# Every second expert's second layer as three f16 products, one decay buffer fewer, and the first item's states summed by TensorE

## The chip, the cores and the metric

The kernel runs on one core of a Trainium2 chip. The core has TensorE (PE in the profile; PEld is its weight load), VectorE (DVE), ScalarE (ACT), GpSimd (POOL) and SyncE (SP), each with a queue of its own that it works off in order. They share an on-chip memory (SBUF) and the accumulators that TensorE writes (PSUM). The metric is the device time of one execution in microseconds.

## The reference, cut to what matters

Eight items of 384 rows (256 token rows, 128 text rows) of 256 features pass three stages:

```python
h = _L0_tok_ref(x, ...)                       # exp(q,k,v) token mixing, 256 rows
h = concatenate([h, txt], axis=1)             # 384 rows
h = h + _L0_attn_ref(_layernorm(h), ...)      # Mamba: 512 channels, 16 states
h = h + _L0_ffn_ref(_layernorm(h), ...)       # 2 rounds of 8 experts

# Mamba, per row t, for each of the 16 states s
h = h * exp(d * A[s]) + (d * u) * b[s];  y = y + h * c[s]

# one round of the experts
hid = silu(einsum('td,efd->tef', x, w1))      # 256 -> 512, "up"
y = einsum('tef,edf->ted', hid, w2)           # 512 -> 256, "down"
z = z + einsum('ted,te->td', y, combine)      # 1 of 2 in each of the best 2 of 4 groups
```

`combine` comes from two softmaxes and a top-k; all 8 experts are computed for all rows.

## The kernel before

Each item goes through token mixing (`project`, `mix`, `tok_kv`, `tok_y`, ... up to `tok_x2`), the Mamba stage and the feed-forward stage. Each engine's order is a table written out by hand: `START` for the first periods, then `PERIOD` once per item. A name such as `up.9.1--` is a unit with its indices and the item it belongs to, counted back from the period. `order(engine)` reads them off. So while TensorE works on the experts of one item, VectorE scans the states of the next, and token mixing of the one after that is woven in. The engines meet through semaphores only.

The Mamba stage has 16 states. `cast.s` (TensorE) spreads row b over 128 partitions in bank 2 of `MP`; `db.s.half` (VectorE) multiplies it with `DU` into banks 0 and 1; `decay.s` (ScalarE) makes `DA`, in one of `DAS` = 3 buffers; `scan.s.half` (VectorE) makes the states in one of three buffers `ST`; `c_times.s` (GpSimd) multiplies them by c; `sum.s` (GpSimd's DMA queue) adds them in memory to `Y`. Each `sum` waits for the one before, and `scan.s` for the sum that frees its buffer. The last state is added by `finish` (VectorE).

The feed-forward stage has 16 experts per item (8 in 2 rounds), of two halves each: `up.n.half` makes `HP` from weights `W1` and rows `ZNT`, both split into an f16 high and low part, in three products (high x high, high x low, low x high), 12 matmuls of 384 columns per 2 blocks of 128 hidden units. `silu.n.fb` (ScalarE) writes `HH`, f32. `down.n.tb` makes one 128-row block of `YP` in 4 f32 products of 256 columns. `add.n.tb` (VectorE) adds it, weighted by `COMB`, to `Z`. `shift`, `lg_exp` and `weigh` make `COMB` for a round.

`W1` is loaded in pieces through `STAGE` (over `HH`), its maximum taken (`w1_max`), scaled to a power of two (`w1_top`, `w1_scale`), loaded again and split (`w1_split` on ScalarE, `w1_low` on GpSimd). `W2` is loaded whole. In token mixing everything passes through bank 3 of `MP`; `widen_x` and `delta` take banks 2 and 3 by turns.

## Time and profile before

| | us |
|---|---|
| median of 3 runs | 1779.06 (1773.75 to 1779.28) |
| profiled execution | 1776.71 |
| its span, first to last instruction | 1774.6 |
| TensorE busy | 1558.6 (88%) |
| VectorE busy | 1342.1 (76%) |
| ScalarE busy | 1084.5 (61%) |
| GpSimd busy | 612.7 (35%) |
| stores of items 0 to 7 issued at | 456.3, 652.6, 847.4, 1044.2, 1239.6, 1434.5, 1619.1, 1771.6 |

Item 0's first `up` starts at 254.43 us. The shares are means over parts that differ: a head in which only item 0 is on its way to the experts, a steady part, and a tail in which item 7's experts run alone. "Busy" is the time in which an engine has at least one instruction under way. An f32 product appears as two matmul records in the trace, an f16 product as one.

### The profile page before, as it was taken

The numbers are of one execution on the slowest core, as the hardware profiler recorded it, in microseconds if no ns is written. First come the engines' busy times: TensorE is split into PE (matmuls) and PEld (weight loads), VectorE is DVE, ScalarE is ACT, GpSimd is POOL, SyncE is SP. The second block draws the span as 40 slices with busy tenths as digits, with TensorE's granted clock in tenths as the row PEclk, the third lists the DMA queues.
The fourth block names the chain that finished last, engine by engine and source line by source line (L and its number), as shares of the span: only waits on it lengthen the run. The fifth ranks groups of instructions, "written<-read, shape, count | busy, mean of one in ns | idle before, by whom it ended". The sixth has DMA issues, their size and how long they took to land. (4 is left out here: it accounts for less than half of the span.)

```text
span 1774.6 us, 22039 instructions
## 1 busy us (share of the span) xinstructions
PE 1558.6 (88%) x7792; PEld 1110.3 (63%) x7792; DVE 1342.1 (76%) x2090; ACT 1084.5 (61%) x1673; POOL 612.7 (35%) x357
## 2 busy tenths in 40 slices
PE   4544279999999999999998999999999999889989
PEld 2212047766776667666776667666776677667767
DVE  3588868898689978998789878998789878773121
ACT  1493239873896559763996479754987387633232
POOL 0356503552155404551255305540355215430000
PEclk8665579999999999999999999999999999999999
DMA  8236502642154504551254405550354316440000
GB/s 303 85 75 133 124 15 56 132 98 63 32 123 88 107 20 94 116 107 33 54 121 90 85 20 112 118 109 20 68 115 90 63 33 131 97 89 10 1 1 10
DMA packets 45706, 143.70 MB, mean 81 GB/s; under 512 B 5642, under 2 KB 26636, under 8 KB 45340
## 3 DMA queue, kind: packets, MB, share of 16 engines
q0 software_dynamic: 17280, 94.38, 26.7%
q1 hardware_dynamic: 28316, 47.91, 9.2%
q8 instruction: 62, 1.02, 0.2%
q14 instruction: 48, 0.39, 0.1%
HBM read 44.36 MB, written 3.54 MB: 27 GB/s over the span
## 5 line engine op out<-in xcount | busy, mean ns | idle before, releaser
L416 PE MATMUL YP<-W,HH 128*128 128x256 f32 x3072 | 715.2, 380 | 0.0
L416 PEld LDWEIGHTS YP<-W,HH 128*128 128x128 f32 x3072 | 574.8, 190 | 98.1 <-issue 10.1
L1025 POOL TENSOR_TENSOR ST<-ST,CB 128x1536 f32<-128x1536 f32 x120 | 415.9, 3466 | 588.7 <-DVE ST L854 583.6
L416 PE MATMUL HP<-ZNT,W 128*128 128x384 f16 x3072 | 551.8, 331 | 19.9 <-DVE ZNT L908 15.4
L854 DVE TENSOR_TENSOR_SCAN ST<-DA,MP 128x768 f32<-128x768 f32 x256 | 448.5, 1752 | 24.6 <-DMA U<-ST 3.8
L676 ACT ACTIVATE HH<-HP,UNSCALE 128x384 f32<-128x384 f32 x512 | 285.4, 578 | 288.4 <-PE HP L416 286.4
L416 PEld LDWEIGHTS HP<-ZNT,W 128*128 128x128 f16 x3072 | 301.2, 99 | 240.0 <-DVE ZNT L908 19.4
L658 ACT ACTIVATE DA<-DEL,CHAN 128x383 f32<-128x383 f32 x512 | 270.4, 602 | 55.8 <-DVE ST L854 54.9
L972 DVE SCALAR_TENSOR_TENSOR Z<-YP,COMB,Z 128x256 f32<-128x256 f32 x384 | 167.2, 476 | 142.1 <-PE YP L416 139.4
L844 DVE TENSOR_TENSOR MP<-DU,MP 128x768 f32<-128x768 f32 x256 | 245.4, 959 | 22.9 <-PE MP L416 7.7
L676 ACT ACT_TABLE_LOAD x128 | 164.2, 1283 | 11.8 <-PE YP L416 9.6
L1035 POOL DMA_DIRECT2D U<-ST x120 | 106.6, 888 | 112.0 <-DMA U<-ST 93.5
L416 PE MATMUL MP<-X2T,WIN 128*128 128x384 f32 x256 | 105.4, 545 | 22.1 <-DVE MP L844 9.2
L658 ACT ACT_TABLE_LOAD x78 | 100.1, 1283 | 1.4
L416 PE MATMUL MP<-BC,PICK 128*128 128x384 bf16 x128 | 44.6, 349 | 62.6 <-DVE MP L844 62.5
L416 PEld LDWEIGHTS MP<-X2T,WIN 128*128 128x128 f32 x256 | 50.5, 210 | 56.6 <-issue 28.4
L611 ACT ACTIVATE ST<-MP,CHAN 128x384 f32<-128x384 f32 x32 | 21.5, 671 | 82.1 <-PE MP L416 57.8
L516 PE MATMUL MP<-WOUT,SZ 128*128 128x256 f32 x192 | 50.8, 411 | 22.1 <-DVE SZ L867 20.8
L783 DVE SCALAR_TENSOR_TENSOR ST<-MP,CHAN,ST 128x383 f32<-128x383 f32 (+2 forms) x96 | 58.2, 612 | 10.9 <-ACT ST L611 8.6
L416 PEld LDWEIGHTS MP<-BC,PICK 128*128 128x128 bf16 x128 | 12.8, 100 | 83.3 <-DVE MP L844 78.1
L516 PEld LDWEIGHTS MP<-WOUT,SZ 128*128 128x128 f32 x192 | 37.3, 205 | 31.1 <-DVE SZ L867 24.2
L1038 POOL TENSOR_TENSOR VE<-MV_B,EPS 128x3 f32<-128x3 f32 x8 | 1.5, 183 | 151.0 <-DVE MV_B L872 151.0
(154 smaller groups left out, 1186.9 us busy)
## 6 DMA issues: line engine op xcount, KB each, us to landing
U<-ST POOLq DMA_DIRECT2D x120, 768.0 KB, 6.4
CB<-rows_c SPq DMA_DIRECT2D x128, 192.0 KB, 3.2
...
```

Of the source, the lines that this page charges most:

```text
L416: return nc.tensor.matmul(out_, lhsT, rhs, start=(k == 0), stop=(k == n - 1))
L516: nc.tensor.matmul(mamba_out(tb), SZ[:, m, own], WOUT[:, m, :], start=(m == 0), stop=False)
L611: a.activation(CONV[:, m, :], MP[:, WIDE[m], 0:T], ACT.Identity, bias=CHAN[:, m, C_CONVB:C_CONVB + 1], scale=CHAN[:, m, TAPS - 1:TAPS]).th ...
L658: ins = a.activation(DA[:, n % DAS, m, 1:], DEL[:, m, 1:], ACT.Exp, scale=CHAN[:, m, C_A + s:C_A + s + 1])
L676: a.activation(HH[:, n % 2, fb, :], HP[:, fb % 2, 0:T], ACT.Silu, scale=UNSCALE[:, 0:1]).then_inc(silued, 1)
L783: ins = v.scalar_tensor_tensor(out=CONV[:, m, j:], in0=xin[:, 0:T - j], scalar=CHAN[:, m, TAPS - 1 - j:TAPS - j], in1=CONV[:, m, j:], op0= ...
L844: v.tensor_tensor(DB.rearrange("p (m t) -> p m t", m=HM), DU[:, own, :], MP[:, 2, 0:T].unsqueeze(1).to_broadcast([P, HM, T]), ALU.mult).th ...
L854: v.tensor_tensor_scan(wide(ST[:, s % RING, own, :]), wide(DA[:, n % DAS, own, :]), DB, 0.0, ALU.mult, ALU.add).then_inc(scanned, 1)
L972: v.scalar_tensor_tensor(out=z[:, tb, :], in0=y_out(c), scalar=COMB[:, n // E, tb, n % E:n % E + 1], in1=z[:, tb, :], op0=ALU.mult, op1=AL ...
L1025: g.tensor_tensor(ST[:, s % RING], ST[:, s % RING], CB[:, n % CBS, :].unsqueeze(1).to_broadcast([P, M, T]), ALU.mult).then_inc(hc_made, 1)
L1035: g.dma_start(Y[:, :, :], ST[:, s % RING], accum_op=ALU.add).then_inc(y_summed, 16)
L1038: g.tensor_tensor(VE3[:, :], MV_B[:, 0, :, 1], EPS[:, 0:TB], ALU.add).then_inc(eps3, 1)
```

## The change

**Second layer.** For even n, `silu` writes f32 to a new buffer `HF`; `hi.n.half` (ScalarE) writes the scaled f16 high part to `HS` (over half of `HH`); `h_scale.n.half` (VectorE) scales `HF` in place; `low_h.n.half` (GpSimd) writes the f16 low part. `down` then has 12 f16 products of 256 columns per block where it has 4 f32 ones. Odd n stay as they are. The even experts' `W2` is loaded through `STAGE`, scaled and split as `W1` is (`w2_max`, `w2_top`, `w2_scale`, `w2_split`, `w2_low`); the odd experts' is loaded by `w2_plain`. The scale is taken out in `weigh`, which is also written with fewer instructions.

**Buffers.** `DAS` is 2; the mask moves to `Z`.

**First item.** Token mixing, `widen_x` and `delta` of item 0 use six PSUM banks. Its states are added up by TensorE (`y_add`, identity weights, into four banks) instead of `sum`. Tokens are loaded before mask and bias; `ew_exp` is a unit in ScalarE's order.

**Order.** All tables are new; the steady part begins one period earlier (`FIRST` 3 to 2).

```diff
-DAS = 3
+DAS = 2
...
-FIRST = 3
+FIRST = 2
...
+        FREE = [MP[:, 3, :], HP[:, 0, :], HP[:, 1, :], YP[:, 0, :], YP[:, 1, :], MP[:, 2, :]]
+        HALF_SUM = [HP[:, :, 0:T], YP[:, :, 0:T]]
+        Y_SUM = [HP[:, 0, 0:T], HP[:, 1, 0:T], YP[:, 0, 0:T], YP[:, 1, 0:T]]
...
+        def pj(i, r):
+
+            return FREE[r if i == 0 else 0]
...
+                elif stage == "y_add":
+                    n, = k
+                    if n:
+                        pe.wait_ge(hc_made, n)
+                    else:
+                        pe.wait_ge(weights_in, ALL_LATER)
+                        pe.wait_ge(y_started, M)
+                    for m in range(M):
+                        mm = matmul(Y_SUM[m], IDENT[:, :], ST[:, (n - 1) % RING, m, :] if n else Y[:, m, :], n, S)
+                    mm.then_inc(y_in_psum, 1)
...
-                    pe.wait_ge(silued, FB * (NX * i + n + 1))
+                    if n % 2:
...
+                        pe.wait_ge(silued, FB * (NX * i + n + 1))
+                    else:
+                        if c == 0:
+                            pe.wait_ge(w2_lowed, E // 2)
+                        pe.wait_ge(low_made, NX * i + n + 2)
...
                     for fb in range(FB):
-                        mm = matmul(y_out(c), HH[:, n % 2, fb, tb * P:(tb + 1) * P], W2[:, n % E, fb, :], fb, FB)
+                        if n % 2:
+                            mm = matmul(y_out(c), HH[:, 1, fb, tb * P:(tb + 1) * P], W2[:, n % E, fb, :], fb, FB)
+                            continue
+                        for t, (a, b) in enumerate(((0, 0), (0, 1), (1, 0))):
+                            mm = matmul(y_out(c), HS[:, a, fb, tb * P:(tb + 1) * P], halves(n % E)[:, b, fb, :],
+                                        3 * fb + t, 3 * FB)
...
+                        if fb % 2 == 0 and NX * i + n:
+                            act.wait_ge(low_made, NX * i + n - 2 + fb // 2 + 1)
+                        to = HF[:, fb, :]
+                    a.activation(to, HP[:, fb % 2, 0:T], ACT.Silu, scale=UNSCALE[:, 0:1]).then_inc(silued, 1)
+                elif stage == "hi":
+                    n, half = k
+                    own = slice(2 * half, 2 * half + 2)
+                    act.wait_ge(silued, FB * (NX * i + n) + 2 * half + 2)
+                    if i == 0 and n == 0:
+                        act.wait_ge(w2_lowed, E // 2)
+                    if half == 0 and NX * i + n >= 2:
                         act.wait_ge(y_done, TB * (NX * i + n - 1))
...
+                    a.activation(HS[:, 0, own, :], HF[:, own, :], ACT.Copy, scale=HSCALE[:, 0:1]).then_inc(hi_made, 1)
...
+                        if i:
+                            dve.wait_ge(y_summed, 16 * ((S - 1) * (i - 1) + s - RING + 1))
+                        else:
+                            dve.wait_ge(y_in_psum, s - RING + 2)
...
+                elif stage == "h_scale":
+                    n, half = k
+                    own = slice(2 * half, 2 * half + 2)
+                    dve.wait_ge(hi_made, NX * i + n + half + 1)
+                    v.tensor_scalar(HF[:, own, :], HF[:, own, :], HSCALE[:, 0:1], None, ALU.mult).then_inc(h_scaled, 1)
...
+                elif stage == "low_h":
+                    n, half = k
+                    own = slice(2 * half, 2 * half + 2)
+                    pool.wait_ge(h_scaled, NX * i + n + half + 1)
+                    g.tensor_tensor(HS[:, 1, own, :], HF[:, own, :], HS[:, 0, own, :], ALU.subtract).then_inc(low_made, 1)
```

In the built instructions, ScalarE loads a function table 270 times before and 210 times now; between the `dt` copies of two middle items 38 times before and 28 now.

TensorE, where item 0's second round begins (`HP<-IDENT,ZN` is `turn_z.1`, `HP<-ZNT,W` an `up` half, `YP<-W,HH` a `down` block, `YP<-WR,ZNT` the logits, `MP<-BC,PICK` a `cast`). Before:

```order
L529 MATMUL HP<-IDENT,ZN 128x128 x6
L416 MATMUL MP<-BC,PICK 128x384
L416 MATMUL HP<-ZNT,W 128x384 x12
L416 MATMUL YP<-WR,ZNT 128x12 x18
L416 MATMUL HP<-ZNT,W 128x384 x24
L416 MATMUL YP<-W,HH 128x256 x4
L416 MATMUL MP<-BC,PICK 128x384
L416 MATMUL HP<-ZNT,W 128x384 x12
```

Now:

```order
L566 MATMUL HP<-IDENT,ZN 128x128 x6
L441 MATMUL MP<-EK,EWT 128x512 x2
L441 MATMUL HP<-ZNT,W 128x384 x12
L441 MATMUL YP<-WR,ZNT 128x12 x18
L441 MATMUL MP<-EK,EWT 128x512 x2
L441 MATMUL HP<-ZNT,W 128x384 x36
L441 MATMUL MP<-BC,PICK 128x384
L472 MATMUL MP<-IDENT,SG 128x128 x4
L441 MATMUL HP<-ZNT,W 128x384 x12
L480 MATMUL MP<-OW,EK 128x256 x2
L483 MATMUL MP<-WRES,X 128x64 x4
L441 MATMUL YP<-W,HH 128x256 x24
```

The first `down` of the round stood after three `up` halves; now five halves and token mixing stand ahead of it, and its two blocks are 24 instructions.

VectorE, at the weighing of a second round in a middle item (`ST<-DA,MP` is a scan, `MP<-DU,MP` a `db`, `RK<-PR` the first of `weigh.1`). Now:

```order
L1014 TENSOR_SCALAR HF<-HF,HSCALE 128x768
L936 SCALAR_TENSOR_TENSOR ST<-DA,MP 128x768
L923 TENSOR_TENSOR MP<-DU,MP 128x768
L936 SCALAR_TENSOR_TENSOR ST<-DA,MP 128x768
L1027 TENSOR_TENSOR RK<-PR 128x48
```

GpSimd there, before (`ST<-ST,CB` is a `c_times`, `U<-ST` a `sum`, `VE` and `RSTD` are `pow1` and `pow2`, `H1<-H1,ROW` is `beta`), and now (`HH<-HF,HH` is `low_h`):

```order
L1025 TENSOR_TENSOR ST<-ST,CB 128x1536
L1035 DMA U<-ST 128x1536
L1008 TENSOR_TENSOR VE1<-MV_T,EPS 128x2
L1010 TENSOR_TENSOR RSTD1<-VE1,HALF 128x2
L1013 TENSOR_TENSOR VE2<-MV_T,EPS 128x3
L1015 TENSOR_TENSOR RSTD2<-VE2,HALF 128x3
L1025 TENSOR_TENSOR ST<-ST,CB 128x1536
L1035 DMA U<-ST 128x1536
L1018 TENSOR_TENSOR H1<-H1,ROW 128x768
```

```order
L1132 TENSOR_TENSOR ST<-ST,CB 128x1536
L1115 TENSOR_TENSOR VE1<-MV_T,EPS 128x2
L1117 TENSOR_TENSOR RSTD1<-VE1,HALF 128x2
L1171 TENSOR_TENSOR HH<-HF,HH 128x768
L1141 DMA U<-ST 128x1536
L1171 TENSOR_TENSOR HH<-HF,HH 128x768
L1120 TENSOR_TENSOR VE2<-MV_T,EPS 128x3
L1122 TENSOR_TENSOR RSTD2<-VE2,HALF 128x3
L1125 TENSOR_TENSOR H1<-H1,ROW 128x768
L1132 TENSOR_TENSOR ST<-ST,CB 128x1536
```

The second `c_times` before stood ahead of `beta`, while `tok_x2` was due on VectorE; it now stands behind it, and the first one runs when `weigh.1` is due.

TensorE in item 0's scans, now (`YP<-ST,IDENT` is half of a `y_add`):

```order
L441 MATMUL MP<-BC3,PICK 128x384
L441 MATMUL HP<-ST,IDENT 128x384
L441 MATMUL HP<-ST,IDENT 128x384
L441 MATMUL YP<-ST,IDENT 128x384 x2
L441 MATMUL MP<-WQ,X 128x192
```

Before, only the first and the last of these rows are there. Each `y_add` stands behind the `cast` of a later state.

## Rows read from the trace of the kernel before

**Rows 1.** Busy time in stretches: engines' us (records), granted clock, DMA share, GB/s.
```profile
0.00:254.40 254.40, 111.58 (x254) 59.93 (x254) 175.66 (x225) 96.49 (x162) 92.83 (x58) 0.65 0.48 128
254.40:456.30 201.90, 195.12 (x997) 138.74 (x998) 171.47 (x263) 141.51 (x214) 74.59 (x43) 0.98 0.36 77
652.60:847.40 194.80, 186.72 (x975) 135.43 (x974) 166.02 (x258) 138.25 (x211) 74.45 (x43) 1.00 0.38 82
1434.50:1619.10 184.60, 168.77 (x882) 123.75 (x880) 133.19 (x206) 111.04 (x174) 70.39 (x38) 0.95 0.39 82
1619.10:1771.60 152.50, 146.49 (x793) 109.93 (x790) 31.46 (x108) 43.67 (x75) 2.85 (x3) 0.98 0.01 3
```

**Rows 2.** VectorE's waits, 652 to 1434 us: total us, times, longest.
```profile
DVE SM L930 <- ACT PR L669: 22.4, 4, 5.6
...
DVE ZN L893 <- POOL RSTD L1048: 1.0, 4, 0.3
```

**Rows 3.** TensorE in order of time: start, us, line, operation.
```profile
803.95 1.89 PE L416 MATMUL YP<-W,HH 128*128 128x256 f32 x8
805.68 1.48 PE L416 MATMUL MP<-X2T,WIN 128*128 128x384 f32 x4
807.00 2.11 PE L416 MATMUL HP<-ZNT,W 128*128 128x384 f16 x12
808.95 1.89 PE L416 MATMUL YP<-W,HH 128*128 128x256 f32 x8
```

**Rows 4.** Groups of f16 weight loads: busy us, mean ns, idle before.
```profile
L416 PEld LDWEIGHTS HP<-ZNT,W 128*128 128x128 f16 x3072 | 301.2, 99 | 240.0 <-DVE ZNT L908 19.4 <-issue 15.1 <-ACT HH L676 11.7
...
L416 PEld LDWEIGHTS YP<-WR,ZNT 128*128 128x128 f16 x288 | 10.0, 99 | 3.0 <-issue 1.4
```

**Rows 5.** Groups on ScalarE and GpSimd: busy us, mean ns, idle before.
```profile
L676 ACT ACT_TABLE_LOAD x128 | 164.2, 1283 | 11.8 <-PE YP L416 9.6
...
L1064 POOL TENSOR_TENSOR W<-HH,W 128x1024 f16<-128x1024 f32 x8 | 17.6, 2202 | 19.7 <-ACT W L691 12.0 <-issue 7.7
...
L691 ACT ACTIVATE W<-HH 128x1024 f16<-128x1024 f32 x8 | 8.5, 1056 | 0.3
```

**Rows 6.** VectorE, GpSimd in time; three VectorE lines with min/median/max ns.
```profile
556.58 4.15 DVE L770 TENSOR_SCALAR EK<-H,MV_T,RSTD 128x256 f32<-128x256 f32 x3
561.20 2.17 DVE L933 TENSOR_TENSOR PR<-PR,SM 128x12 f32<-128x12 f32 x1
...
556.74 3.51 POOL L1025 TENSOR_TENSOR ST<-ST,CB 128x1536 f32<-128x1536 f32 x1 [2.33 <-DVE ST L854]
...
561.21 2.12 POOL L1018 TENSOR_TENSOR H<-H,ROW 128x768 f32<-128x768 f32 x1
...
L933 DVE TENSOR_TENSOR PR<-PR,SM x16: 170/172/2179, 272.7 to 1706.7; 128x12 f32<-128x12 f32 x16
...
L817 DVE TENSOR_SCALAR ST<-ST x8: 959/960/960, 93.3 to 1429.0; 128x1536 f32<-128x1536 f32 x8
...
L897 DVE TENSOR_SCALAR ZN<-Z,RMS x24: 345/348/355, 348.1 to 1692.6; 128x256 f32<-128x256 f32 x24
```

**Rows 7.** The head: TensorE and VectorE in time, and VectorE's maxima as a group.
```profile
18.51 1.65 PE L416 MATMUL MP<-WQ,X 65*128 65x192 f32 x4 [5.35 <-DVE EK L732]
30.15 3.03 PE L416 MATMUL MP<-EK,EWT 128*128 128x512 f32 x4 [2.85 <-DVE SG L741]
63.52 5.26 PE L416 MATMUL MP<-X2T,WIN 128*128 128x384 f32 x8 [4.29 <-DVE ST L783]
84.14 4.64 PE L416 MATMUL MP<-DT,WDT 16*128 16x384 f32 x6 [4.50 <-DVE BC L805]
...
L977 DVE TENSOR_REDUCE WMAX<-HH 128x2 f32<-128x1024 f32 x8 | 9.5, 1209 | 6.6 <-DMA HH<-in_w 6.6
...
101.58 0.96 DVE L844 TENSOR_TENSOR MP<-DU,MP 128x768 f32<-128x768 f32 x1
210.95 1.75 DVE L854 TENSOR_TENSOR_SCAN ST<-DA,MP 128x768 f32<-128x768 f32 x1 [3.82 <-DMA U<-ST]
```

More of the change, by code:

```diff
@@ L123 @@
[L123 to L125 removed]
+        mask tok_kv.0 w1_max.0 tok_kv.1 tok_kv.2 tok_kv.3 w1_max.1 w1_max.2 tok_y.0 tok_y.1 w1_max.3 tok_stats
+        tok_norm w1_max.4 tok_x2 w1_max.5 conv.0 w1_max.6 conv.1 w1_max.7 conv.2 conv.3 w2_max.0 w1_top bc xb.0
+        xb.1 xb.2 xb.3 w2_max.2 ope w2_max.4 pick w1_scale del w2_max.6 db.0.0 w2_top scan.0.0 db.0.1 scan.0.1
@@ new lines @@
+        db.13.1 scan.13.1 db.14.0 scan.14.0 db.14.1 scan.14.1 db.15.0 scan.15.0 db.15.1 scan.15.1 finish.0
+        conv.0+ conv.1+ finish.1 conv.2+ conv.3+ out_stats.0 bc+ out_stats.1 out_stats.2 xb.0+ xb.1+ out_norm
+        xb.2+ zn.0.0 xb.3+ zn.0.1 zn.0.2 ope+ low.0 z del+ h_scale.0.0 shift.0 h_scale.0.1 db.0.0+ scan.0.0+
+        weigh.0 db.0.1+ add.0.0 add.0.1 add.0.2 scan.0.1+ db.1.0+ add.1.0 scan.1.0+ db.1.1+ scan.1.1+
+        h_scale.2.0 db.2.0+ add.1.1 scan.2.0+ h_scale.2.1 add.1.2 db.2.1+ scan.2.1+ db.3.0+ add.2.0 scan.3.0+
@@ new lines @@
+        db.8.0- add.6.0-- scan.8.0- add.6.1-- db.8.1- tok_kv.2 scan.8.1- db.9.0- add.6.2-- add.7.0-- scan.9.0-
+        add.7.1-- add.7.2-- tok_kv.3 db.9.1- zn.1.0-- zn.1.1-- zn.1.2-- scan.9.1- low.1-- tok_y.0 db.10.0-
+        scan.10.0- db.10.1- shift.1-- h_scale.8.0-- tok_y.1 h_scale.8.1-- scan.10.1- db.11.0- scan.11.0-
+        db.11.1- scan.11.1- weigh.1-- add.8.0-- db.12.0- tok_stats add.8.1-- add.8.2-- h_scale.10.0-- scan.12.0-
+        h_scale.10.1-- tok_norm db.12.1- add.9.0-- tok_x2 scan.12.1- db.13.0- add.9.1-- scan.13.0- db.13.1-
@@ new lines @@
+        scan.13.1- add.9.2-- add.10.0-- db.14.0- add.10.1-- scan.14.0- h_scale.12.0-- add.10.2-- db.14.1-
+        h_scale.12.1-- scan.14.1- add.11.0-- add.11.1-- db.15.0- add.11.2-- scan.15.0- db.15.1- add.12.0--
+        scan.15.1- conv.0 conv.1 finish.0- finish.1- add.12.1-- conv.2 add.12.2-- h_scale.14.0-- out_stats.0-
+        out_stats.1- h_scale.14.1-- conv.3 out_stats.2- out_norm- zn.0.0- add.13.0-- zn.0.1- bc add.13.1-- z-
+        xb.0 zn.0.2- xb.1 add.13.2-- add.14.0-- low.0- xb.2 xb.3 add.14.1-- ope del add.14.2-- add.15.0--
@@ L193 @@
+        low_h.0.0- low_h.0.1- low_h.2.0- low_h.2.1- c_times.0 sum.0 c_times.1 sum.1 c_times.2 sum.2 low_h.4.0-
     """,
 }
-FIRST = 3
+FIRST = 2
 def order(engine):
@@ L960, in _ @@
+                    v.scalar_tensor_tensor(out=comb[:, :, :, 0], in0=first, scalar=UNSCALE2[:, 0:1], in1=weight,
+                                           op0=ALU.mult, op1=ALU.mult).then_inc(weighed[j], 1)
                 elif stage == "add":
```

468 lines of the change are left out of this document (251 added, 217 removed).

## The prediction

> **What bounds the kernel now.** I read the stretches between stores first. The windows are cut where item 0's feed-forward part begins (254.4 us) and at the stores that end items 0, 2, 3, 6 and 7. In a middle item [rows 1] TensorE is busy 186.7 of 194.8 us at a granted clock of 1.00, VectorE 166.0, ScalarE 138.3, GpSimd 74.4. So the steady part is TensorE's, with 8.1 us idle per item. It fills five full items, 978.2 us between 456.3 and 1434.5. Item 0 is slightly longer (201.9), item 6 shorter (184.6), and item 7 runs alone in 152.5, of which TensorE works 146.5. The head, 254.4 us, is another regime: TensorE is busy 111.6 us of it, clock 0.65, and VectorE 175.7.
>
> VectorE looks free in the steady part and nearly isn't. Four middle items show 13 kinds of wait, from 22.4 down to 1.0 us, together 88.6, so 22 us per item [rows 2]. Idle per item is 29; the other 7 us are short gaps between dependent instructions that no order removes. VectorE therefore needs about 166 + 7 = 173 us per item.
>
> **Part 1: the second layer on TensorE.** Each `down` block is 4 f32 products of 256 columns, and an f32 product is two matmul records. Eight records take 805.68 - 803.95 = 1.73 us, 216 ns each [rows 3]; a block is one set of 8. The f16 products of `up`, 384 columns, run 12 in 808.95 - 807.00 = 1.95 us, 162.5 ns each, which is 384 columns at 2.4 GHz and 2.5 ns more. The trace has no f16 product of 256 columns. By columns it is 256/2.4 + 2.5 = 109 ns. Bounds: 162.5 ns above (the 384-column row), 106.7 below. I take 109, since the f16 weight loads under it last 99 ns each [rows 4], and where only 12 columns follow a load, 288 of them occupy 10.0 us, 35 ns each: a load needn't stand in line with the matmul. A new block is 12 x 0.109 = 1.31 us; the saving is 0.42 us. There are 3 blocks in 8 even experts per item: 24 x 0.42 = **10.1 us per item**, 81 us in eight. At the upper bound each block would cost 1.95 and the item would lose 5.3 us.
>
> **Part 2: what splitting the hidden layer costs the others.** Per item there are 8 even experts in 2 halves, so 16 of each new instruction, on 768 elements per partition.
> - ScalarE `hi`: 1024 elements took 1056 ns [rows 5], so about 0.84 us, 13.5 us per item. Against it the built order has 28 table loads per middle item where 38 stood, each 1283 ns: -12.8. ScalarE stays near 139 us. Nothing for the end.
> - GpSimd `low_h`: 1024 elements took 2202 ns, so 1.7 us, 27 us per item; GpSimd goes from 74 to 101 us. Hidden by itself. The chain of one half (`hi` 0.84, `h_scale` 0.6, `low_h` 1.7, some 4 us with the silu ahead and the hand-overs) ends before the first `down` that wants it: TensorE's order has other blocks between the `up` and its `down` nearly everywhere, worth 5 to 9 us.
> - VectorE `h_scale`: f32, one tensor from SBUF. 256 elements took 348 ns, 1536 took 960 [rows 6], so 768 take 0.59 us, 9.5 us per item.
> - Collisions. At 556.58 three `tok_x2` of 256 elements took 4.15 us where three such at 348 ns take 1.0; GpSimd's `c_times` runs from 556.74 for 3.51. At 561.20 a 12-element multiply of two SBUF tensors took 2.17 us beside GpSimd's 2.12 us addition [rows 6]. So a one-tensor f32 VectorE instruction on SBUF, and one with two SBUF tensors, stand still while GpSimd works. `h_scale` is of the first kind, and GpSimd will be busy 101/189 = 54% of the time. Below, nothing; if they meet at random, 0.54 x half of an average instruction, about 0.7 us each, 11 us per item. In the order most `h_scale` come two or more VectorE instructions after a scan that frees `c_times`, or while GpSimd waits for that very `h_scale`; only the second half meets the first half's `low_h`. I take 5.
> - The weighing has 5 small instructions fewer (0.17 us [rows 6] and a gap each, twice: -2) and loses the collision it has now (-2), but `weigh.1` now stands right behind a scan that releases a 3.5 us `c_times`: +4. `tok_x2` moves ahead of the `c_times` it meets now: -3.
>
> The Trainium skill ("GPSIMD Engine Reference", Key points) states this as a shared SBUF interface, contended by VectorE instructions in a two-port mode or with two SBUF inputs. It speaks against putting `h_scale` there; the two rows agree with it.
>
> VectorE's need: 173 + 9.5 + 5 - 2 - 2 + 4 - 3 = 184.5 us per item. TensorE's: 186.7 - 10.1 = 176.6, and with its present 8.1 us of idle 184.7. The two come out level. Two engines that both run in order can't both be full, so I give back 4 us of the gain: **6 us less in each of the five middle items**, 189.6 us. Fewer decay buffers (`DAS` 3 to 2) belong in that 4: ScalarE may start decay s only when scan s-2 is through, still more than one 5.4 us step ahead, and ScalarE's silu work, queued behind such a wait, is what TensorE's `up` banks wait for. Bounds for it 0 to 4 us.
>
> Item 0 and item 6 save 7 each. Item 7, with no scans beside it, keeps 9 of the 10.1.
>
> **Part 3: the head.** Spread over six PSUM banks, item 0 loses waits for its one bank: 5.35, 2.85, 4.29 and 4.50 us [rows 7], 17 us. The second-layer maxima (1.2 us each [rows 7], two of them between `ope` and the first `db`) and the scale chain moved there give 4 back: the first `db`, at 101.58, comes 13 us earlier. The scans that follow are VectorE's, 5.4 us a step (twice 0.96 and 1.75 us); their wait of 3.82 us for the accumulating DMA at 210.95 goes. In its place TensorE sums: 16 `y_add` of 8 records. A 384-column f32 record takes (807.00 - 805.68)/4 = 0.33 us at full clock, 2.6 us a step, 5.3 at half clock. Cover is the 5.4 us step: `cast` stands ahead of the `y_add` that would hold it up, so I price it at 0, up to 2 us a step (25 us) if the clock stays low and casts come late. Second-layer scaling costs 1.2. `finish` follows its last scan at once (-2), but `ope` and ScalarE's `ln` now stand ahead of `low.0` and `high.0` (+3). Head: -13 - 3.8 + 1.2 - 2 + 3, about **-15 us**, bounds -25 and +10. The split of the second layer (4 times 2.2 us on GpSimd) is hidden by its idle time there.
>
> **Sum**, against the profiled span of 1774.6: head 239.4, item 0 194.9, five items 978.2 - 30 = 948.2, item 6 177.6, item 7 143.5: 1703.6 us. The profiled execution took 1776.7, 2.1 more than its span, and the median of the runs is 2.4 above that. Forecast **1708 us**.
>
> **Rivals.**
> 1. TensorE stays the only bound (15%). For: VectorE's 22 us of waits can all be filled, and the new order moves `lg_exp` well ahead of `weigh`, the longest of them. Every item saves the full 10: 4 more in five items, 3 in two, 1 in the last, 1703.6 - 27 = 1677, 1681 as a median.
> 2. VectorE takes over (15%): collisions cost the 11 us of the random case. Its need is 190.5, with 5 us of waits it can't fill 195.5. Middle items gain nothing, head and tail remain: 1703.6 + 30 + 7 + 4 = 1745, 1749 as a median.
> 3. Weight loads don't hide behind 256 columns (4%): 106.7 + 29 ns, the pace of the shortest load-and-matmul pairs, gives 136 ns, a block of 1.63 us and 2.4 us per item. Time 1708 + 8 x 7.7 = 1770. Against: the 162.5 ns of the 384-column pairs hold no such term. The Trainium skill ("TensorE: Matmul & The Clock Gate", Back-to-back issue gap) says that the pace of short matmuls is set by both operations; this rival is that rule.
> 4. Slower (7%): each `h_scale` is issued just as GpSimd starts an instruction. VectorE has 194.8 - 179.5 = 15 us per item to spare before collisions of `h_scale`, so from 0.95 us per instruction on with every wait filled, the items get longer than today. At 2.5 us each: 179.5 + 40 + 5 = 225 us per item, 1703.6 + 7 x 35 = 1950. Against: GpSimd's queue holds the `low_h` that needs it, and while it waits there nothing collides.
> 5. The head eats its own gain, the rest stays small, and nothing measurable is left (3%).
>
> **Numbers.** My forecast with its own spread, 1690 to 1730, has 56%. Under 1668 or over 1760 I leave out rivals 3, 4 and 5 and the ends of the others, under 2 in 10. A measurement of this kernel tells some 0.3% (5 us) from no change: faster 0.90, within 0.3% 0.03, slower 0.07.
>
> **What would show it.** The f16 `down` matmuls at 109 ns from start to start, 12 in 1.31 us; stores about 189 us apart; `up` of item 0 at about 239 us; TensorE's idle per middle item up from 8 to about 13 us, its waits naming VectorE; the `h_scale` group at a mean near 0.9 us with a median of 0.6; 28 table loads per item. I would be wrong if the `h_scale` mean passes 2 us, if the 12 matmuls take 1.6 us, or if `cast` in the head waits behind `y_add`.

## The result and the profile after

The changed kernel takes **1750.66 us** (median of four runs, 1749.88 to 1752.59) beside 1778.64 us for the kernel before on the same chip: a ratio of 0.985, interval 0.9835 to 0.9862. That is 28 us faster. The forecast was 71 us faster. The profiled execution took 1752.59 us, its span is 1750.7 us.

Stretches of the changed kernel, columns as in [rows 1]: the head up to item 0's first `up`, item 0, a middle item, item 6, item 7.

```profile
0.00:250.00 250.00, 151.90 (x386) 88.45 (x386) 179.45 (x238) 110.81 (x174) 89.04 (x48) 0.75 0.28 91
250.00:459.35 209.35, 190.61 (x1107) 134.18 (x1107) 177.72 (x271) 146.47 (x229) 101.10 (x60) 0.97 0.35 73
653.87:848.64 194.77, 180.99 (x1070) 128.79 (x1070) 172.60 (x265) 137.59 (x218) 100.75 (x60) 0.98 0.38 82
1428.93:1607.32 178.39, 160.10 (x974) 115.06 (x975) 139.47 (x209) 116.58 (x182) 96.81 (x55) 0.95 0.40 86
1607.32:1748.10 140.78, 134.32 (x873) 100.27 (x871) 39.68 (x113) 53.27 (x87) 29.30 (x19) 0.98 0.01 4
```

| stretch | before | forecast | after | after - forecast |
|---|---|---|---|---|
| head | 254.4 | 239.4 | 250.0 | +10.6 |
| item 0 | 201.9 | 194.9 | 209.3 | +14.4 |
| five middle items | 978.2 | 948.2 | 969.6 | +21.4 |
| item 6 | 184.6 | 177.6 | 178.4 | +0.8 |
| item 7 | 152.5 | 143.5 | 140.8 | -2.7 |
| behind the last store | 3.0 | 0 (left out of the sum) | 2.6 | +2.6 |
| span | 1774.6 | 1703.6 | 1750.7 | +47.1 |

Items 6 and 7 came as forecast. The head, item 0 and the middle items did not. The prices of the matmuls are not at fault. TensorE in order of time, to be read beside [rows 3]: one f16 block takes 871.08 - 869.77 = 1.31 us, two take 895.68 - 893.07 = 2.61.

```profile
869.77 1.47 PE L441 MATMUL YP<-W,HH 128*128 128x256 f16 x12
871.08 1.14 PE L441 MATMUL HP<-ZNT,W 128*128 128x384 f16 x6
...
893.07 2.78 PE L441 MATMUL YP<-W,HH 128*128 128x256 f16 x24
895.68 0.82 PE L441 MATMUL MP<-WQ,X 65*128 65x192 f32 x4
```

The new work: `h_scale` with min/median/max ns. `h_scale` collides with GpSimd far less than feared: its mean is 92.8 us / 128 = 0.73 us beside a median of 0.61, 1.8 us per item where I had put 5.

```profile
L1014 DVE TENSOR_SCALAR HF<-HF,HSCALE x128: 587/612/2547, 255.6 to 1731.3; 128x768 f32<-128x768 f32 x128
```

`low_h` and `hi` as groups, with busy us, mean ns and idle before:

```profile
L1171 POOL TENSOR_TENSOR HH<-HF,HH 128x768 f16<-128x768 f32 x128 | 216.8, 1710 | 499.5 <-DVE HF L1014 499.5
L744 ACT ACTIVATE HH<-HF,HSCALE 128x768 f16<-128x768 f32 x128 | 117.6, 931 | 5.6 <-PE YP L441 3.6
```

Waits in the four middle items from 653.9 to 1428.9 us (total us, times, longest), TensorE's:

```profile
PE YP L441 <- DVE Z L1061: 19.4, 15, 3.7
PE MP L441 <- DVE MP L923: 9.7, 9, 2.0
```

and VectorE's, beside [rows 2]:

```profile
DVE Z L1061 <- PE YP L441: 13.0, 10, 2.7
DVE RK L1027 <- ACT PR L720: 11.0, 4, 2.8
DVE ZN L980 <- POOL RSTD L1154: 8.3, 4, 2.1
```

TensorE waits for VectorE's `add` (L1061), VectorE elsewhere for TensorE's blocks: neither is full, and each holds the other.

**Where a middle item's time goes.** The granted clock splits TensorE's busy time. I cut four middle items (items 2 to 5) into 80 windows; "lost to half clock" is the sum of window length x (1 - granted clock), and the rest of the busy time is work at full clock. Idle time inside such a window is counted as lost too, so this measure is somewhat too large: in the combined run below, 5.1 us lost go with an item that is 4.2 us longer.

| us per item | item | work at full clock | idle | lost to half clock |
|---|---|---|---|---|
| before | 195.5 | 186.7 | 8.4 | 0.4 |
| forecast | 189.6 | 176.6 | 13.0 | none |
| after | 193.8 | 177.1 | 12.8 | 3.9 |

Work and idle time have the forecast's size; the missing 4 us are time in which TensorE works at 1.2 GHz. The longest such place of an item, at the first experts of round 2 (VectorE, GpSimd, TensorE):

```profile
947.27 1.75 DVE L936 TENSOR_TENSOR_SCAN ST<-DA,MP 128x768 f32<-128x768 f32 x1
949.35 3.27 DVE L1030 TENSOR_TENSOR RK<-RK,LOWER 128x48 f32<-128x48 f32 x1
955.09 0.48 DVE L1061 SCALAR_TENSOR_TENSOR Z<-YP,COMB,Z 128x256 f32<-128x256 f32 x1
955.49 0.95 DVE L923 TENSOR_TENSOR MP<-DU,MP 128x768 f32<-128x768 f32 x1
958.28 0.87 DVE L1061 SCALAR_TENSOR_TENSOR Z<-YP,COMB,Z 128x256 f32<-128x256 f32 x2
...
949.11 3.44 POOL L1132 TENSOR_TENSOR ST<-ST,CB 128x1536 f32<-128x1536 f32 x1 [1.20 <-DVE ST L936]
...
958.91 6.36 PE L441 MATMUL YP<-W,HH 128*128 128x256 f32 x16 [3.73 <-DVE Z L1061]
```

The scan releases `c_times`, and the fourth instruction of `weigh.1` (48 elements) stands still until GpSimd is through. The adds come late, TensorE waits 3.73 us, and its next 16 records take 6.36 us where two sets of 8 took 3.5 [rows 3]. The granted clock around it is 0.5 to 0.6.

**The head**, in order of time: GpSimd, TensorE, VectorE.

```profile
98.23 3.43 POOL L1132 TENSOR_TENSOR ST<-ST,CB 128x1536 f32<-128x1536 f32 x1
107.95 0.38 POOL L1179 PARTITION_ALL_REDUCE TOP2W<-TOP2W  x1 [6.29 <-issue]
115.75 3.42 POOL L1132 TENSOR_TENSOR ST<-ST,CB 128x1536 f32<-128x1536 f32 x1 [7.41 <-issue]
...
119.22 2.93 PE L441 MATMUL HP<-ST,IDENT 128*128 128x384 f32 x4 [9.77 <-POOL ST L1132]
...
124.93 0.96 DVE L923 TENSOR_TENSOR MP<-DU,MP 128x768 f32<-128x768 f32 x1 [8.73 <-PE MP L441]
```

The first `db` comes at 84.17 us, 17.4 earlier than before (I had 13). Then the maximum over partitions for `W2` takes GpSimd out for 14 us though it works 0.38 us; `y_add` waits for `c_times`, `cast` stands behind `y_add`, `db` behind `cast`.

### The profile page after: what moved, and what is told of

Its sections match the earlier page's. It is cut to its first block and busy times, and to the rows that moved or that the text cites. A ratio compares the mean times of both kernels' runs of the same rounds, so it can differ in the third digit from the quotient of the medians.

```text
span 1750.7 us, 24213 instructions
## 1 busy us (share of the span) xinstructions
PE 1542.9 (88%) x8688; PEld 1082.4 (62%) x8688; DVE 1396.8 (80%) x2149; ACT 1116.2 (64%) x1749; POOL 819.8 (47%) x475
## 5 line engine op out<-in xcount | busy, mean ns | idle before, releaser
L441 PE MATMUL YP<-W,HH 128*128 128x256 f16 (+1 forms) x3840 | 640.6, 320 | 40.8 <-DVE Z L1061 32.8
L441 PEld LDWEIGHTS YP<-W,HH 128*128 128x128 f16 (+1 forms) x3840 | 518.7, 138 | 142.1 <-issue 52.3
L441 PE MATMUL HP<-ZNT,W 128*128 128x384 f16 x3072 | 540.7, 329 | 20.4 <-DVE ZNT L995 8.5
L936 DVE TENSOR_TENSOR_SCAN ST<-DA,MP 128x768 f32<-128x768 f32 x256 | 447.6, 1749 | 34.5 <-DMA U<-ST 10.8
L1171 POOL TENSOR_TENSOR HH<-HF,HH 128x768 f16<-128x768 f32 x128 | 216.8, 1710 | 499.5 <-DVE HF L1014 499.5
L735 ACT ACTIVATE HH<-HP,UNSCALE 128x384 f32<-128x384 f32 x256 | 143.4, 578 | 189.7 <-PE HP L441 167.8
L1061 DVE SCALAR_TENSOR_TENSOR Z<-YP,COMB,Z 128x256 f32<-128x256 f32 x384 | 175.1, 474 | 99.5 <-PE YP L441 98.3
L735 ACT ACTIVATE HF<-HP,UNSCALE 128x384 f32<-128x384 f32 x256 | 142.0, 576 | 95.5 <-PE HP L441 94.8
L1141 POOL DMA_DIRECT2D U<-ST x105 | 93.6, 891 | 101.1 <-DMA U<-ST 89.4
L744 ACT ACTIVATE HH<-HF,HSCALE 128x768 f16<-128x768 f32 x128 | 117.6, 931 | 5.6 <-PE YP L441 3.6
L1014 DVE TENSOR_SCALAR HF<-HF,HSCALE 128x768 f32<-128x768 f32 x128 | 92.8, 726 | 25.0 <-ACT HH L744 24.7
L441 PE MATMUL MP<-X2T,WIN 128*128 128x384 f32 x244 | 93.8, 514 | 4.3 <-DVE ST L862 1.9
```

What stands on the lines that cost most here:

```text
L441: return nc.tensor.matmul(out_, lhsT, rhs, start=(k == 0), stop=(k == n - 1))
L735: a.activation(to, HP[:, fb % 2, 0:T], ACT.Silu, scale=UNSCALE[:, 0:1]).then_inc(silued, 1)
L744: a.activation(HS[:, 0, own, :], HF[:, own, :], ACT.Copy, scale=HSCALE[:, 0:1]).then_inc(hi_made, 1)
L936: v.tensor_tensor_scan(wide(ST[:, s % RING, own, :]), wide(DA[:, n % DAS, own, :]), DB, 0.0, ALU.mult, ALU.add).then_inc(scanned, 1)
L1014: v.tensor_scalar(HF[:, own, :], HF[:, own, :], HSCALE[:, 0:1], None, ALU.mult).then_inc(h_scaled, 1)
L1061: v.scalar_tensor_tensor(out=z[:, tb, :], in0=y_out(c), scalar=COMB[:, n // E, tb, n % E:n % E + 1], in1=z[:, tb, :], op0=ALU.mult, op1=AL ...
```

## The experiments

All times are medians in us; each ratio is against the kernel before on the same chip. The changed kernel itself has 0.985; it was not run again beside the others, so where a run is compared with it, the two ratios say what the medians can't. Units moved are shown as a piece of the order tables.

### Which engine paces the middle items?

**Without `h_scale`.**

```diff
-pool.wait_ge(h_scaled, NX * i + n + half + 1)
+pool.wait_ge(hi_made, NX * i + n + half + 1)
```

with all `h_scale` units out of VectorE's tables. The low part is then that of an unscaled value, so the kernel tells the time without this load and no longer computes the reference.

> The changed kernel without the scaling of the hidden layer's f32 copy on VectorE (16 instructions per item, 11.6 us of VectorE's time); GpSimd subtracts as soon as the high part is there, so the low part is computed from an unscaled value. If VectorE's load is what holds the middle items: 7 to 11 us less per item, 1750 - 8 x 9 = about 1680 us. If TensorE's own work and single waits at the round boundary hold them: 2 us per item, about 1735 us.

Measured: 1728.1, ratio 0.972 (0.9704 to 0.9744), 23 us less than the changed kernel. VectorE's load drops by 10.2 us per item, the item by 3.5 (193.8 to 190.3). Between the two expectations. Item 0 gives most for one item: 202.2 instead of 209.3.

**One f16 product instead of three.**

```diff
-for t, (a, b) in enumerate(((0, 0), (0, 1), (1, 0))):
-    mm = matmul(y_out(c), HS[:, a, fb, ...], halves(n % E)[:, b, fb, :], 3 * fb + t, 3 * FB)
+mm = matmul(y_out(c), HS[:, 0, fb, ...], halves(n % E)[:, 0, fb, :], fb, FB)
```

> The changed kernel with one f16 product instead of three in the second layer of the even experts (the two small products are left out): 192 matmuls of 0.109 us less per item on TensorE, 21 us. If TensorE paces the middle items: 18 to 21 us less each, about 1750 - 150 = 1600 us. If VectorE does (its idle time is 17 us per item of which some 7 can't be filled): at most 6 to 10 us less each, 1670 to 1700 us.

Measured: 1747.6, ratio 0.983 (0.9811 to 0.9847). With 21.5 us of TensorE's work per item gone the item gets *longer*, 197.8. Neither expectation. Four middle items of this run:

```profile
648.52:1439.71 791.19, 676.94 (x3513) 454.28 (x3512) 693.49 (x1057) 552.28 (x866) 402.80 (x237) 0.93 0.38 81
```

and TensorE's longest waits in them:

```profile
PE YP L441 <- DVE Z L1060: 39.1, 16, 6.9
PE MP L441 <- DVE MP L922: 23.9, 23, 2.3
```

Both waits name VectorE, the first has doubled from 19.4 us. The clock is 0.93: idle time is 28.6 us per item (12.8 in the changed kernel), and 13.6 us are lost to half clock (3.9). So TensorE's load isn't the bound of the changed kernel, and work taken from it is returned as waiting and as slower work. Why the item gets even longer is not shown.

**Both at once.**

> The changed kernel with both relieved: no scaling of the hidden layer (11.6 us of VectorE less per item) and one f16 product instead of three in the even experts' second layer (21 us of TensorE less per item; the low part is still made, but not used). Theory 4 (without the scaling, VectorE alone sets the pace at its 162 us of work and 22 us of idle): middle items of about 184 us, total about 1690 us. Theory 5 (without the scaling TensorE is the bound again at 190 us): with its relief the items fall to VectorE's pace too, 184. Theory 6 (neither engine's load, but round trips between engines that neither change touches): items stay at 188 to 191 us, total about 1725 us.

VectorE's scaling and two of the three products are left out together. Measured: 1736.4, ratio 0.975 (0.9729 to 0.9776); items of 196.3 with 25.8 idle and 15.2 lost to half clock. Theories 4 and 5 are out: neither engine's load alone sets the pace. Theory 6 comes nearest, and the item even exceeds its range.

**A fourth product** (low x low), real work put back:

```diff
-for t, (a, b) in enumerate(((0, 0), (0, 1), (1, 0))):
+for t, (a, b) in enumerate(((0, 0), (0, 1), (1, 0), (1, 1))):
```

> The changed kernel with a fourth f16 product (low part by low part) in the even experts' second layer: 96 matmuls of 0.109 us per item, so TensorE's work at full clock is back at 187.5 us per item, as it was before the change. If TensorE's load sets the pace: 10 us more per item, 1750 + 80 = 1830 us. If the saved time was lost to waits and to the half clock that follows them: the middle items stay at 194 to 196 us with idle time down to some 7 us and hardly any time at half clock, total 1750 to 1765 us.

Measured: 1791.2, ratio 1.0085 (1.0055 to 1.0116). Work at full clock is up by 9.4 us per item, idle down by 4.3, the item up by 5.9: between the two. More than half of the added work shows; none of what was removed in the run with one product does. On this reading the changed kernel stands near the point where TensorE stops being the bound.

This run tells something else. Four middle items of the kernel before and of this run:

```profile
652.60:1434.50 781.90, 748.30 (x3897) 542.06 (x3896) 664.23 (x1032) 553.32 (x841) 297.72 (x172) 1.00 0.38 81
655.89:1454.60 798.71, 764.74 (x4666) 556.22 (x4664) 695.06 (x1057) 552.92 (x866) 403.75 (x237) 0.98 0.37 80
```

TensorE has the same work at full clock per item (186.7 before, 186.5 here) and the same idle time (8.4 and 8.5). But 4.7 us are lost to half clock where 0.4 were, and the item takes 199.7 us instead of 195.5. So the amount of idle time alone doesn't say how much goes at half clock.

**Every second layer in f32 again.** No `hi`, `h_scale`, `low_h`; head and order stay.

```diff
-mm = matmul(y_out(c), HS[:, a, fb, ...], halves(n % E)[:, b, fb, :], 3 * fb + t, 3 * FB)
+mm = matmul(y_out(c), h_in[:, fb, ...], W2[:, n % E, fb, :], fb, FB)
```

> The changed kernel with every second layer in float32 again: no high and low parts of the hidden layer, the 16 ScalarE copies, 16 VectorE scalings and 16 GpSimd subtractions per item gone; the even experts' hidden layers use the third buffer in turn; the head's loads, maxima and scale stay. It leaves what the new order of all engines and the head give without the f16 products. TensorE's need goes back up by 10 us per item, VectorE's down by 11.6. If TensorE paces the items: 8 x 8 us slower than the changed kernel, about 1810 us. If VectorE paces them: the same or faster, 1745 to 1755.

Measured: 1768.6, ratio 0.994 (0.991 to 0.996). Middle items 194.6: 185.1 of work, 6.1 idle, 3.4 lost:

```profile
651.62:1429.95 778.33, 753.95 (x3898) 550.15 (x3897) 643.17 (x993) 500.91 (x802) 296.71 (x172) 0.98 0.38 82
```

By the medians the f16 products are worth 18 of the 28 us (16 by the ratios), head and order the rest. In its profiled run (1761.8, the lowest of its five) the five middle items take 3 us more than the changed kernel's, and item 7, where TensorE has nothing beside it, 9 more; item 6 takes 177.3 us, 1 less.

Two things follow, as far as one profiled run each can tell. In a middle item the f16 products take 8.0 us off TensorE's work and give back 6.7 as idle time and 0.5 at half clock: 194.6 to 193.8, less than 1 us of gain. Their gain between the two profiled runs lies in item 7. And the half clock comes with the new order and buffers, not with the f16 products: here TensorE idles less than before the change (6.1 us, 8.4) and still loses 3.4 us where it lost 0.4.

**`h_scale` on ScalarE**, with the two head and order changes of the next parts (1732.4 without it):

> The kernel of the run before it (early weighing, early maxima) with the scaling of the hidden layer's f32 copy on ScalarE instead of VectorE: 16 instructions of some 0.84 us per item, so ScalarE goes from 138 to 152 us busy per item and VectorE loses 11.6. If VectorE's load holds the middle items: 3.5 to 5 us per item as in the run without the scaling, about 25 us less than the run before it, some 1708 us. If ScalarE's queue then holds up the silu work that TensorE's banks wait for: no gain or a loss, 1730 to 1745 us.

Measured: 1735.6, ratio 0.975 (0.972 to 0.978): no gain. Middle items are 192.9 against 194.5, item 6 5.7 us longer, and TensorE waits for silu 18 us in four items where it waited 5 in the changed kernel.

### The waits at the round boundary

**`weigh.1` earlier; the adds earlier.**

```diff
 # PERIOD, VectorE, first run
-db.11.1- scan.11.1- weigh.1-- add.8.0--
+db.11.1- weigh.1-- scan.11.1- add.8.0--
 # second run
-add.8.0-- db.12.0- tok_stats add.8.1-- add.8.2--
+add.8.0-- add.8.1-- add.8.2-- db.12.0- tok_stats
```

> The changed kernel with one VectorE unit in another place: the weighing of the second round stands ahead of the second half of scan 11 instead of behind it, so that it no longer runs beside the GpSimd multiplication (3.4 us) which that scan releases. Theory 1 (order at the round boundary): the 3.27 us that one small instruction takes there fall to 0.2, TensorE's wait of 3.7 us for the adds and the following 16 matmul records at half clock (6.4 us instead of 3.5) go, some 6 us in each of 7 items, total about 1750 - 40 = 1710 us. Theory 2 (VectorE simply has no room): only the 3 us on VectorE go, and less than half of that reaches the end: 1740 to 1745. Theory 3 (TensorE would have waited somewhere else anyway): 1748 to 1751.

> The changed kernel with two VectorE units in another place: the second and third addition of expert 8 stand directly behind the first, ahead of the first state multiplication of step 12 and of the token statistics. Theory 1 (order at the round boundary): TensorE's 3.7 us wait shrinks to some 1.5 because the two accumulator banks come free about 3 us earlier, clock stays up, 3 to 5 us per item, 1720 to 1730 us. Theory 2 (VectorE has no room): the scans are 3 us later instead, no gain, 1747 to 1755.

Measured: 1742.5, ratio 0.982 (0.977 to 0.987), and 1750.1, ratio 0.986 (0.983 to 0.989). The collision goes, and of its 3 us on VectorE 1 or less reaches the end of each middle item on the mean (193.0 from 193.8); theory 2 fits the total, though the interval overlaps that of the changed kernel. The mean hides two things. The half clock behind the adds, 106 to 117 us behind the store in all five items of the changed kernel, is gone in all five here; but in two of them another has come in, 170 to 187 us behind the store. These take 194.2 and 196.2 us, the other three 191.2 to 192.5. (In the run that also moves the head's block, three of the five have it, and the mean of the middle items is 194.5.) And item 6 takes 172.9 us where the changed kernel's takes 178.4 (173.3 to 175.0 in four later runs with this order and `h_scale` on VectorE). The earlier adds gain nothing.

**The first wait filled.** Twelve more matmuls, whose result is not used, between `down.7.2` and `cast.10`, where TensorE waits 2.04 us for `db` and, one `cast` later, 0.87 us for `zn`:

```diff
+elif stage == "fill":
+    for n in range(12):
+        matmul(HP[:, 0, 0:T], W1[:, 0, 0, n % KB, 0:P], ZNT[:, 0, 0, n % KB, :], 0, 1)
```

> The changed kernel with 12 more f16 matmuls of 384 columns (1.95 us at full clock, result unused) between an item's last down block of the first round and the cast that follows, where TensorE waits 2.04 us and, after a second wait of 0.87 us, ran 3.3 us at half clock. If the half clock comes from these waits: the clock stays at 1.00 there and each of 8 items gains 1 to 2 us, total 1735 to 1745 us. If the clock falls for another reason: no gain, 1750 to 1755. If the wait's real length is set by the work before it: 2 us more per item, 1765.

Measured: 1750.7, ratio 0.987 (0.984 to 0.990): no gain in the total. The half clock at that place, there in four of the changed kernel's five items, is gone in all five. In two of them another stretch at half clock has come in, 172 to 187 us behind the store, and these take 197.0 and 196.3; the other three 192.8 to 193.2.

**All found so far together** (early `weigh.1`, the head of the next part, the filled wait, and item 0's order below):

> Early weighing, early maxima, item 0's other order and the filled wait together. Against the run with the first two alone (1732 us): 4 us less from item 0, and 8 from the filled wait if the clock holds, some 1720 us; if neither bears out, 1732 to 1736 us.

Measured: 1722.4, ratio 0.970 (0.968 to 0.972). Five middle items of its profiled run, one per line, show the clock's price with everything else equal:

```profile
447.10:637.13 190.03, 179.93 (x1085) 127.89 (x1082) 169.57 (x265) 137.92 (x218) 100.77 (x60) 1.00 0.39 84
637.13:831.21 194.08, 183.93 (x1081) 129.92 (x1082) 169.92 (x265) 138.09 (x218) 100.72 (x60) 0.97 0.38 82
831.21:1021.08 189.87, 179.86 (x1085) 127.95 (x1082) 169.71 (x265) 137.81 (x218) 100.76 (x60) 1.00 0.39 84
1021.08:1210.83 189.75, 179.64 (x1082) 127.90 (x1082) 169.67 (x265) 137.86 (x218) 100.78 (x60) 1.00 0.39 84
1210.83:1404.85 194.02, 183.94 (x1081) 129.91 (x1082) 169.48 (x265) 138.10 (x218) 100.77 (x60) 0.97 0.39 82
```

Same instructions, VectorE busy 169.5 to 169.9 in all, TensorE's idle time 10.1 us in all (190.03 - 179.93, 194.08 - 183.93). Three items hold the clock and take 189.8 to 190.0 us; two lose 5.1 us to half clock, in one stretch each, and take 194.0 and 194.1. One such stretch costs 4.2 us.

**The next wait filled.** The later stretch comes behind a wait of 1.25 us for the `bc` copies. Two last runs: the combination without item 0's order, and the same with a block of ready work in that wait:

```diff
 # PERIOD, TensorE
-delta.1 down.14.0-- delta.2
+down.14.0-- delta.1 delta.2
```

> Early weighing, early maxima and the filled wait, without the other order of item 0: that order cost item 0 four us in the run of its own, so some 2 to 4 us less than the combined run, 1718 to 1721 us. Middle items of 190 us where no stretch at half clock occurs and of 194 where it does.

> The same kernel with the second delta product behind expert 14's first down block on TensorE instead of ahead of it, so that the 1.25 us wait for the bc copies is filled with 1.3 us of ready work. If that wait brings the half clock (5 us lost in two of five items, and some more in the last ones): all middle items at 189 to 190 us, total 5 to 12 us less than the run before it, about 1710 us. If the half clock comes whatever stands there: no difference.

Measured: **1714.5**, ratio 0.966 (0.9638 to 0.9681), and 1716.8, ratio 0.966 (0.964 to 0.968). The second shows no difference. Its wait is now 1.10 us for the next `delta`, and its items lose 0, 3.4, 0, 1.7, 1.7 us at that place, the first run's 0, 5.2, 3.4, 0, 0. That this one wait brings the half clock is not shown; why some items keep the clock there and others don't stays open.

### The head

**The second maximum over partitions: earlier, left out, and beside the first one.** Where it is left out, each partition has a scale of its own. In the last run, `w2_max` fills VectorE's idle time ahead of `bc` (4.2 us) and the all-reduce follows GpSimd's first at once. The diff is of the first and the third run:

```diff
 # START, GpSimd, first run
-w1_scale w1_low.0 c_times.0 w1_low.1 w1_low.2 c_times.1 w2_scale
+w1_scale w1_low.0 w2_scale c_times.0 w1_low.1 w1_low.2 c_times.1
 # third run (with weigh.1 early): GpSimd, VectorE, SyncE
+w1_scale w2_scale w1_low.0 c_times.0
+w2_max.0 w1_top w2_max.2 w2_max.4 bc w2_max.6 w2_top xb.0
+w2_load.2 w2_load.4 w2_load.6 c_rows
```

> The changed kernel with GpSimd's second maximum over partitions ahead of its first state multiplication instead of behind the second. The 14 us that GpSimd stands still around it (101.7 to 115.8 us) then begin at 85. Theory G (this block is what lengthens the head): VectorE's 8.7 us wait at 116 goes and some 3 us appear at scan 3, the first up of item 0 is 4 to 6 us earlier, 1744 to 1746 us. Rival N (TensorE's sums at half clock hold the scans): no change, within 2 us of 1750.

> The changed kernel with the maximum over partitions of the second layer's weights left out (GpSimd adds the column to itself instead, so the scale is each partition's own). Theory G: the gaps of 6.3 and 7.4 us around it on GpSimd go, VectorE's 8.7 us wait goes, the first up of item 0 is 8 to 10 us earlier, about 1741 us. Rival N: at most 2 us.

> The changed kernel with the early weighing, and with the head's second-layer maxima earlier: two of them fill VectorE's 4.2 us of idle time ahead of the bc copies (60.5 to 64.7 us), the third follows these copies, their loads are issued ahead of the row transfer, and GpSimd's second maximum over partitions follows its first one directly, in a stretch (61 to 82 us) where GpSimd has nothing to do. Theory G (GpSimd's 14 us block holds the head): the first db comes 2 us earlier, the 7 to 9 us wait goes, first up of item 0 at about 237 us, and with the early weighing in all about 1730 us. Rival N (the scans' waits come from TensorE's half clock, whichever order GpSimd has): no earlier than 243 us, 1738 to 1742 us.

Measured: 1757.6, ratio 0.989 (0.986 to 0.992); 1743.1, ratio 0.981 (0.978 to 0.983); 1732.4, ratio 0.974 (0.971 to 0.976). Left out, item 0's first `up` comes at 238.7 us instead of 250.0: theory G. Put at 85 us it does harm, with one wait of 12.9 us at 110: the block meets the scans' start. In the third run `up` comes at 236.3. These times scatter: over ten profiled runs whose head is the changed kernel's they go from 243.1 to 252.0 with a mean of 247.6, over the five with the third run's head from 233.9 to 238.8 with a mean of 235.5. The shift is 12 us, 2 of them from VectorE's filled idle time. GpSimd in the third run:

```profile
60.28 0.38 POOL L1167 PARTITION_ALL_REDUCE TOPW<-TOPW  x1 [18.35 <-DVE TOPW L1092]
69.92 0.35 POOL L1180 PARTITION_ALL_REDUCE TOP2W<-TOP2W  x1 [9.26 <-DVE TOP2W L1077]
80.56 3.46 POOL L1176 TENSOR_TENSOR W<-HH,W 128x1024 f16<-128x1024 f32 x1 [10.29 <-ACT W L761]
```

The second one starts as soon as VectorE hands over its input; the gap behind it lies in time in which GpSimd has nothing to do.

**The first item's states by DMA again**, with the maximum in place and left out:

```diff
-y_in_psum waits, y_add.0 ... y_add.15 on TensorE
+y_summed waits, sum.0 ... sum.14 on GpSimd's DMA queue
```

> The changed kernel with the first item's states summed by accumulating DMAs again, as in the kernel before; all else stays. If TensorE's sums cost what I priced (nothing) and remove the last DMA wait of 3.8 us: 4 us slower than the changed kernel, 1754 us. If they hold up the casts and scans: 5 to 15 us faster, 1735 to 1745 us.

> The changed kernel with the second maximum over partitions left out and the first item's states summed by accumulating DMAs, both at once: with the two single runs it tells whether the 16.5 us that TensorE's sums are worth come from the sums themselves or from the block on GpSimd, which also issues the DMAs. If from the sums: 1743 + 16 = about 1759 us. If from the block: 1743 + 4 (the last DMA wait) = about 1747 us.

Measured: 1767.2, ratio 0.994 (0.992 to 0.996), and 1759.0, ratio 0.989 (0.987 to 0.991). TensorE's sums are worth 16.5 us with the block and 15 to 16 without: four times what I had put. I had put the one DMA wait of the old head, 3.8 us. With DMA sums in the new head, which also loads and splits the second layer's weights there, VectorE waits 24 us for them, and 15 us with the maximum left out; a sum takes 6.7 us from issue to landing where it took 5.8. The stretch of the scans, with DMA sums:

```profile
84.00:218.00 134.00, 35.23 (x81) 19.01 (x81) 98.95 (x97) 68.67 (x114) 93.37 (x48) 0.50 0.61 141
```

and in the changed kernel:

```profile
84.00:211.00 127.00, 83.13 (x201) 47.09 (x201) 96.81 (x96) 68.23 (x113) 80.61 (x34) 0.73 0.22 66
```

With DMA sums `finish` also waits for the last of them, while TensorE comes out of the scans at half clock:

```profile
227.51 0.96 DVE L940 TENSOR_TENSOR ST<-ST,U 128x768 f32<-128x768 f32 x1 [6.81 <-DMA U<-ST]
```

TensorE's sums aren't free either: with the maximum left out VectorE waits 5.2 us for `y_add` and 1.8 us for `cast`.

**Item 0's order.** Its stretch holds waits of 1.56 us (for expert 3's silu) and 2.21 us (for expert 2's low part).

```diff
 # START, VectorE and ScalarE
-add.1.0 scan.1.0+ db.1.1+ scan.1.1+ h_scale.2.0 db.2.0+ add.1.1 scan.2.0+ h_scale.2.1
+add.1.0 h_scale.2.0 h_scale.2.1 scan.1.0+ db.1.1+ scan.1.1+ db.2.0+ add.1.1 scan.2.0+
-decay.2+ y_init+ silu.3.0
+silu.3.0 decay.2+ y_init+
```

> The changed kernel with three units of item 0 in another place: the two scalings of expert 2's hidden layer ahead of item 1's scan 1 on VectorE, and expert 3's first silu ahead of item 1's decay 2 on ScalarE. TensorE waited 1.56 and 2.21 us for them at 283 and 289 us and ran 3 us at half clock behind the second. If these waits are what makes item 0 long: 4 to 6 us less in item 0's stretch, total about 1745 us. If they only move to the next place: within 2 us of 1750.

Measured: 1758.5, ratio 0.991 (0.989 to 0.993): slower. The wait for the low part is gone, but the one for silu has grown to 4.36 us, and one for `db` ahead of it from 0.86 to 3.87:

```profile
286.05 0.34 PE L441 MATMUL MP<-BC,PICK 128*128 128x384 bf16 x1 [3.87 <-DVE MP L923]
291.93 2.10 PE L441 MATMUL HP<-ZNT,W 128*128 128x384 f16 x6 [4.36 <-ACT HH L735]
```

Item 0 takes 213.2 us instead of 209.3; in the combined runs 212.9 with this order and 205.7 and 207.7 without. Nine profiled runs with the changed kernel's order and units for item 0 go from 205.7 to 212.1, so how much of the 8 us in the total lies here is not settled.

## Why the prediction was wrong

Right: the direction and the range (1750.7 lies in 1668 to 1760); the f16 block at 1.31 us; TensorE's work at full clock in a middle item (177.1, forecast 176.6); waits that name VectorE; `low_h` at 1.71 us; the f16 products' gain in item 7 (9, forecast 9). Right in size, but by luck: item 6 (178.4, forecast 177.6), whose gain is there with f32 products too (177.3), and the idle time of 12.8 us (forecast 13), as VectorE is less loaded than I had it (item 4). Rival 3 is out by the pace, rival 4 by the `h_scale` mean of 0.73 us, rival 1 by the idle time of 12.8 us and by the run with one product, rival 5 by the 28 us. Rival 2 gave the right time (1749) for a wrong reason: it had VectorE full through collisions of `h_scale`, 11 us per item. They cost 1.8, and VectorE is busy 172 us and waits 17 (the sum of its waits in four items is some 67 us).

Wrong, in the order of size:

1. **"TensorE's: 186.7 - 10.1 = 176.6" and "6 us less in each of the five middle items", +21 us.** I counted TensorE's work at the durations of [rows 3], all at full clock, and gave back only idle time. Time at half clock stood in the sum at nothing. It is 3.9 us per item where there were 0.4, nearly the whole difference between 193.8 and 189.6; at the combined run's rate (4.2 us of item for 5.1 lost) an estimate of 3.2. In the combined run the items without it take 189.8 to 190.0 us. That this is so near the forecast's 189.6 is partly luck, as that kernel also has 2 us of unused matmuls in place of idle time. The Trainium skill ("TensorE: Matmul & The Clock Gate", A second HAM failure mode: psum-queue depth-cycling) describes a TensorE that idles briefly between groups of matmuls while it goes through PSUM banks, and loses throughput to changes of its clock. This case's trace agrees in that short waits, of 1.25 to 3.7 us, come ahead of the stretches at half clock. The prediction used that page for the pace of matmuls alone, not for the waits it forecast.

   The term doesn't follow from the idle time alone, though: with the fourth product it is 4.7 us for 8.5 us of idle time, with the f32 second layer 3.4 for 6.1, in the kernel before 0.4 for 8.4. By these runs it is the price of the new order and buffers. What the f16 products themselves bring to a middle item is less than 1 us; the rest of the gain I had given them is returned as idle time.
2. **Item 0 "saves 7", +14 us.** It saves the 7 in work (190.8 to 183.3 at full clock) and loses 12 in idle time (6.8 to 18.8) and 3 at half clock, which are there with f32 second layers too. The chain that "ends before the first `down` that wants it" did not do so here: TensorE waits 1.90 and 2.21 us for `low_h`. Seven of the 14 us go with `h_scale`. The rest is not settled; the order I tried did not shorten it.
3. **"Second-layer scaling costs 1.2" and `y_add` "at 0", +10.6 us together.** The scaling chain's VectorE instructions cost that. Its GpSimd instruction costs the head 11 us between two profiled runs, 9 against the mean of the ten, and 7.5 us by the medians (1750.7 - 1743.1), and I had not looked at the gaps around the one already there. The trace of the kernel before has them, ahead of the scans:

```profile
59.36 0.38 POOL L1060 PARTITION_ALL_REDUCE TOPW<-TOPW  x1 [5.94 <-issue]
67.44 2.12 POOL L1064 TENSOR_TENSOR W<-HH,W 128x1024 f16<-128x1024 f32 x1 [7.70 <-issue]
```

   `cast` behind `y_add` was named as the thing that would make me wrong, and it is where the block reached VectorE. The sums by TensorE, in turn, brought 16 us where I had 4 (the last DMA wait), since DMA sums would have been waited for much longer in the new head, so two misses partly cancel.
4. **"weigh.1 ... +4"** had the right size on VectorE (3.27 us) and was already in the sum. Taking it away brings less than 1 us per middle item: an engine's busy time is not the item's time when neither engine is full. My sum for VectorE was too large all the same: 177.5 us of busy time per item (184.5 less the 7 of short gaps) where it shows 172.2. So "the two come out level" did not hold as I had worked it out.
5. The 2.6 us behind the last store were left out of the sum. The windows of [rows 1] end at the stores of items 0, 1, 2, 5, 6 and 7, not of the items that the prediction's first paragraph names; no number hangs on that.

With the head's block moved, `weigh.1` moved and one wait filled with matmuls that nothing needs, the kernel takes 1714.5 us, 3.4% (3.2 to 3.6) under the kernel before and 6 us over the forecast.
